# Two quads of the last seven units summed on ScalarE and GpSimd, and the interest's bias folded into the first layer's shift

## What was changed

**Two helped units.** In units 58 and 61 (`HELPED`) DVE sums only the first quad's two columns. For the other quad ACT copies the spread weights, 128x400, out of PSUM into `help_attn` (`help_copy`), POOL multiplies them by `kept` into `help_product`, and ACT sums the product of each column by a copy that accumulates (`help_sum`, two instructions). `spread_attn` and stage 1 of the layers wait for both kinds of sum.

**The bias.** `store_interest` is gone; stage 1 multiplies the attended sums directly. PE multiplies `bi` by the interest's weights of the first layer once, in unit 5 (`FOLD_AT`), into a column of `attn_ps`; ACT copies it to `fold_bias` after `relu(5)`; POOL adds it to the shift of the first layer in `constants()`, which now runs behind its second split. The first `spread_attn` waits for that copy.

**Parts and places.** The first part of the layers ends with unit 56 (228 columns; the second has 28), so its stage 1 no longer waits for unit 57, and `mean(0)` comes one unit earlier in DVE's list. `mean(1)` moves ahead of unit 57. In the last split the fourth sum of unit 59 goes between `part_a` and `rest`. On PE stage 0 of the second part moves ahead of the spread of unit 62. On ACT the dummy sigmoid moves behind the first layer's activation, and the first part's output ahead of the second part's first layer.

**Warm-ups.** MORE_WARMUPS 6 to 4, GAP_WARMUPS 4 to 2, TAIL_WARMUPS 6 to 2.

```diff
-MORE_WARMUPS = 6
-GAP_WARMUPS = 4
-TAIL_WARMUPS = 6
+MORE_WARMUPS = 4
+GAP_WARMUPS = 2
+TAIL_WARMUPS = 2
...
-PART_UNITS = UNITS - 6
+HELPED = (UNITS - 6, UNITS - 3)
+PART_UNITS = FREE_AT
...
+            for n, unit in enumerate(HELPED):
+                pool.wait_ge(help_copied, n + 1)
+                wait(pool, help_summed, 2 * n)
+                pool.tensor_tensor(help_product[:, :, :], help_attn[:, :, :], kept[:, (2 * unit + 1) % KEPT_SLOTS, :, :],
+                                   ALU.mult).then_inc(help_multiplied, 1)
...
+            def help_copy(n):
+                unit = HELPED[n]
+                act.wait_ge(attn_spread, unit + 1)
+                wait(act, help_multiplied, n)
+                act.activation(help_attn[:, :, :].rearrange("p v s -> p (v s)"), attn_banks(unit)[:, 1, 0:QCOLS],
+                               ACT.Copy).then_inc(help_copied, 1)
+            def help_sum(n):
+                act.wait_ge(help_multiplied, n + 1)
+                for v in range(2):
+                    col = UNIT_PAIRS * HELPED[n] + 2 + v
+                    act.activation(help_out[:, v, :], help_product[:, v, :], ACT.Copy,
+                                   accum_out=attended[:, col:col + 1]).then_inc(help_summed, 1)
...
+                if unit == FOLD_AT:
+                    act.wait_ge(fold_product, 1)
+                    act.activation(fold_bias[:, :], attn_ps[:, 1, 0:1], ACT.Copy).then_inc(fold_ready, 1)
...
-                    wait(pe, attn_summed, UNIT_PAIRS * (unit - 1 if unit > FREE_AT else unit))
+                    last = unit - 2 if unit > FREE_AT else unit - 1
+                    wait(pe, attn_summed, sums_before(last + 1))
+                    wait(pe, help_copied, helped_before(last + 1))
...
-                    pe.wait_ge(interest_ready, n + 1)
+                    pe.wait_ge(attn_summed, sums_before(pairs.stop // UNIT_PAIRS))
+                    wait(pe, help_summed, 2 * helped_before(pairs.stop // UNIT_PAIRS))
...
+                if unit == FOLD_AT:
+                    pe.wait_ge(late_landed, 16)
+                    pe.wait_ge(bias_ready, 1)
+                    pe.matmul(attn_ps[:, 1, 0:1], w1[0:EMB, 0, :], param("bi", slice(0, EMB)),
+                              start=True, stop=True).then_inc(fold_product, 1)
...
+                        pe.wait_ge(fold_ready, 1)
```

More of the change, by code:

```diff
@@ L192, in build, with helped_before, sums_before @@
         block = ctx.enter_context(nc.Block())
+        def helped_before(unit):
+            return sum(u < unit for u in HELPED)
+        def sums_before(unit):
+            return UNIT_PAIRS * unit - 2 * helped_before(unit)
         def wait(eng, semaphore, value):
@@ L294, in _ @@
                     mask(j + 2)
+                if j == 1:
+                    constants()
+            for n, unit in enumerate(HELPED):
[3 more added lines that the diff above has]
+                                   ALU.mult).then_inc(help_multiplied, 1)
         @block.scalar
@@ L351, in _ @@
                 relu(unit)
+                if unit == FOLD_AT:
+                    act.wait_ge(fold_product, 1)
+                    act.activation(fold_bias[:, :], attn_ps[:, 1, 0:1], ACT.Copy).then_inc(fold_ready, 1)
+            help_copy(0)
             exponent(LAST)
+            help_sum(0)
+            mlp_stage(0, 1)
             act.activation(table_loader[:, :], param("bo", slice(0, 1)), ACT.Sigmoid)
-            for stage in range(1, 4):
-                mlp_stage(0, stage)
+            mlp_stage(0, 2)
+            help_copy(1)
+            mlp_stage(0, 3)
+            help_sum(1)
+            mlp_stage(0, 4)
             mlp_stage(1, 1)
             mlp_stage(1, 2)
-            mlp_stage(0, 4)
             mlp_stage(1, 3)
@@ L456, in mlp_stage @@
                 if stage == 1:
[L457 removed]
+                    pe.wait_ge(attn_summed, sums_before(pairs.stop // UNIT_PAIRS))
+                    wait(pe, help_summed, 2 * helped_before(pairs.stop // UNIT_PAIRS))
                     for h in range(2):
                         rows = slice(64 * h, 64 * h + 64)
[L460 removed]
+                        product = pe.matmul(z1[:, h, pairs], w1[rows, 0, :], attended[rows, pairs],
                                             start=False, stop=True, skip_group_check=True)
@@ L543, in attended_sum @@
             def attended_sum(unit, pairs=range(UNIT_PAIRS)):
+                if unit in HELPED:
+                    pairs = range(2)
                 dve.wait_ge(attn_spread, unit + 1)
@@ L549, in attended_sum @@
                     col = UNIT_PAIRS * unit + c
-                    wait(dve, attn_summed, col - 3)
+                    if unit > 0:
+                        dve.wait_ge(attn_summed, sums_before(unit - 1) + (c + 1 if c < 2 or unit - 1 not in HELPED else 0))
                     dve.tensor_tensor_reduce(scratch[:, at, v, :], banks[:, at, v * SEQ:(v + 1) * SEQ], kept[:, q % KEPT_SLOTS, v, :],
@@ L576, in mean @@
                                   ALU.mult).then_inc(average_ready, 1)
-            def store_interest(n):
-                pairs = MLP_PARTS[n]
-                dve.wait_ge(attn_summed, pairs.stop)
-                dve.tensor_scalar(interest[:, pairs], attended[:, pairs], param("bi"), None,
-                                  ALU.add).then_inc(interest_ready, 1)
             dve.memset(warmup[:, :], 0.0).then_inc(warmup_cleared, 1)
@@ L612, in _ @@
             first = UNITS - DELAY
+            mean(1)
             attended_sum(first)
-            store_interest(0)
-            mean(1)
             attended_sum(first + 1)
             maximum(LAST)
-            attended_sum(first + 2)
+            attended_sum(first + 2, (0, 1, 2))
             invert(LAST)
@@ L628, in _ @@
                               ALU.mult, ALU.mult).then_inc(split_steps, 1)
+            attended_sum(first + 2, (3,))
             dve.wait_ge(split_steps, done + 1)
@@ L638, in _ @@
                 attended_sum(unit)
-            store_interest(1)
 def kernel(**inputs):
```

42 lines of the change are left out of this document (26 added, 16 removed).

## The computation

```python
cand = candidate_features @ Wi + bi
hist = history_features @ Wi + bi
hidden = relu((cand @ Wq)[:, None, :] + hist @ Wk)
attn = softmax(where(mask, hidden @ Wv, -1e9), axis=1)
interest = einsum('bs,bse->be', attn, hist)
avg = sum(hist * mask[:, :, None], axis=1) / lens
x = concatenate([interest, cand, avg], axis=1)
x = relu(_bn(x @ W1 + b1, g1, be1, m1, v1))     # 192 -> 128
x = relu(_bn(x @ W2 + b2, g2, be2, m2, v2))     # 128 -> 64
x = relu(_bn(x @ W3 + b3, g3, be3, m3, v3))     # 64 -> 32
return sigmoid(x @ Wo + bo)[:, 0]
```

## The kernel as it stood

| | us |
|---|---|
| median of 3 runs (211.07 to 211.45) | 211.17 |
| the profiled execution's own time | 211.21 |
| its span in the trace | 208.9 |
| PE busy | 200.3 |
| DVE busy | 176.1 |
| ACT busy | 104.9 |
| POOL busy | 62.4 |
| last load of history issued | 170.9 |

### Its profile

One profiled execution on the slowest core, in us unless ns is written; L12 is line 12 of the kernel. 1 busy time (PEld: TensorE's weight loads), 2 busy tenths in 40 slices (PEclk: granted clock), 3 DMA queues, 4 the chain that ended last, 5 costly groups with the idle time before them and its releaser, 6 DMA issues.

```text
span 208.9 us, 6364 instructions
## 1 busy us (share of the span) xinstructions
PE 200.3 (96%) x2126; PEld 76.8 (37%) x2126; DVE 176.1 (84%) x1086; ACT 104.9 (50%) x302; POOL 62.4 (30%) x112
## 2 busy tenths in 40 slices
PE   7999999999999999999999999999999999997783
PEld 3423334343433434343433334343434333343422
DVE  0458688989899898989898998989898989998890
ACT  2145455535465454555354654545553546546523
POOL 7903231506060412315060604223150606040000
PEclk9999999999999999999999999999999999999995
DMA  6999999797969797897979796988979793000000
GB/s 184 400 422 416 418 413 403 239 342 246 329 243 326 228 323 286 265 350 241 325 252 313 239 344 224 301 306 291 326 219 338 248 328 149 0 5 0 3 0 0
DMA packets 10225, 53.72 MB, mean 257 GB/s; under 512 B 1105, under 2 KB 2001, under 8 KB 10194
## 3 DMA queue, kind: packets, MB, share of 16 engines
q1 hardware_dynamic: 9906, 52.95, 71.5%
q10 hardware_dynamic: 288, 0.37, 0.6%
HBM read 53.32 MB, written 0.00 MB: 255 GB/s over the span
## 4 chain that ended last, share of the span: by engine, by line
PE 92%; DVE 5%; issue 1%; ACT 1%; DVEq 0%; ACTq 0%
PE hist_ps L396 45%; PE key_ps L411 21%; PE score_ps L422 12%; PE attn_ps L441 8%; DVE scratch L552 3%; PE score_ps L366 3%; PE hist_ps L411 0%; ACT result L334 0%; DVE kept L539 0%; PE hist_ps L460 0%; DVE attended L552 0%; PE attn_ps L480 0%; PE attn_ps L378 0%; DVE interest L581 0%; PE attn_ps L370 0%
## 5 line engine op out<-in xcount | busy, mean ns | idle before, releaser
L306 ACT ACTIVATE hidden<-key_ps,query 128x200 f32<-128x200 f32 x252 | 86.9, 427 | 53.9 <-PE key_ps L411 53.7
L539 DVE SCALAR_TENSOR_TENSOR kept<-item,lens,hist_ps 128x200 f32<-128x200 f32 x256 | 93.0, 421 | 10.2 <-PE hist_ps L396 10.2
L396 PE MATMUL hist_ps<-history,params 128*64 128x400 f32 x512 | 100.3, 512 | 0.0
L552 DVE CUSTOM_DVE_ANT_0 scratch<-attn_ps,kept 128x200 f32<-128x200 f32 x240 | 74.2, 363 | 0.5 <-PE attn_ps L441 0.5
L411 PE MATMUL key_ps<-kept,params 64*64 64x400 f32 x504 | 54.7, 505 | 0.4 <-DVE kept L539 0.2
L396 PEld LDWEIGHTS hist_ps<-history,params 128*64 128x64 f32 x512 | 31.0, 136 | 63.8 <-issue 62.8
L259 POOL TENSOR_SCALAR attn<-weights,inv_sum 128x200 f32<-128x200 f32 x15 | 6.5, 432 | 111.5 <-DVE inv_sum L567 111.5
L422 PE MATMUL score_ps<-hidden,wv_rows 128*32 128x200 f32 x512 | 25.3, 336 | 1.2 <-ACT hidden L306 1.1
L314 ACT ACTIVATE weights<-scores,neg_max 128x200 f32<-128x200 f32 x16 | 7.4, 462 | 33.8 <-DVE neg_max L561 33.8
L441 PE MATMUL attn_ps<-parts,spread 64*64 64x200 bf16 x480 | 21.9, 258 | 1.8 <-DVE parts L636 1.5
L539 DVE DVE_READ_ACCUMULATOR kept<-item,lens,hist_ps 128x1 f32 x256 | 21.9, 86 | 0.0
(11 more groups left out here) (69 smaller groups left out, 58.0 us busy)
## 6 DMA issues: line engine op xcount, KB each, us to landing
history<-history_dram SPq DMA_DIRECT2D x63, 800.0 KB, 5.3
history<-history_dram SPq DMA_DIRECT2D x2, 400.0 KB, 5.1
candT<-candidates_dram SPq DMA_DIRECT2D x1, 256.0 KB, 5.8
params<-parameters_dram SPq DMA_DIRECT2D x1, 248.5 KB, 12.4
params<-parameters_dram ACTq DMA_DIRECT2D x1, 226.5 KB, 2.5
lens_raw<-lengths_dram ACTq DMA_DIRECT2D x1, 136.0 KB, 4.2
probability<-result SPq DMA_DIRECT2D x1, 2.0 KB
```

What stands on the lines that cost most here:

```text
L306: act.activation(hidden[:, g % HID_SLOTS, v, :], banks[:, v, at * SEQ:(at + 1) * SEQ], ACT.Relu, bias=query[:, 2 * g + v:2 * g + v + 1]).t ...
L396: product = pe.matmul(hist_ps[64 * h:64 * h + 64, g % 2, 0:QCOLS], param("wi"), history[:, slot, h, 2 * at:2 * at + 2, :].rearrange("f p s ...
L539: dve.scalar_tensor_tensor(out=kept[:, g % KEPT_SLOTS, u, :], in0=item[:, :], scalar=pair_len[:, col:col + 1], in1=hist_ps[:, g % 2, u * S ...
L552: dve.tensor_tensor_reduce(scratch[:, at, v, :], banks[:, at, v * SEQ:(v + 1) * SEQ], kept[:, q % KEPT_SLOTS, v, :], 1.0, 0.0, ALU.mult, A ...
```

## Expected

PE (92% of the span) was taken to bound the stream and DVE the tail; 211.21 - 1.15 + 0.05 - 0.3 + 0.3 + 0.1 = 210.2 us, range 209.4 to 211.0, with 55% on 210.0 to 210.5.

## On the chip

The edit saved 0.62% of the run time.

| | before | after |
|---|---|---|
| median, us (20 executions each) | 211.38 (210.64 to 213.07) | 210.07 (209.57 to 211.71) |
| ratio, 95% interval | | 0.9938 (0.992 to 0.9956) |
| the profiled execution's own time | 211.21 | 210.15 |
| its span | 208.9 | 208.1 |
| time around the span | 2.3 | 2.05 |

The change makes the kernel 0.6% faster, and the whole interval lies beyond the 0.2% that a measurement can tell. The forecast was 210.2. Its sum, though, was one of the span, and the span became 0.8 shorter where the sum said 1.0; the other 0.26 of the profiled 1.06 came from the time around the span, of which the prediction said nothing. And within the span the stream came out 0.6 worse and the tail 0.4 better than forecast.

What follows compares the result with a forecast made beforehand.

Steps and rivals of the forecast that it cites:

- start (`keys(0)`): Start of PE's list: with fewer warm-ups the first whole-load projection starts at about 9.8, bound by the load; -0.3 us.
- fold: PE's stream, units 5 and 6: bias product +0.18 and first spread's wait for ACT's copy +0.13; together +0.3 us.
- `mean(0)`: Unit 60: its two DVE operations delay the masked sums, so PE's next projection waits; +0.1 us, bounds 0 and 0.2.
- tail to unit 60's spread: Last superblock: less DVE work lets the scores release the maximum, so unit 60's spread starts at 197.3, 0.95 us earlier.
- from there to stage 1: Unit 60's spread to the second part's stage 1, at 202.5 released by the helper's sums; stage 1 gains 1.15 in all.
- later chain: Serial chain behind the second part's stage 1: 28 columns instead of 24 cost +0.05 us.
- three ends: Work ahead of the second part's stage 1: PE's output product ends about 202.35, DVE's sums 202.1, helper's sums 202.5.
- "not at all": Sign that the start's forecast is wrong: a start that moves by 0.6 or not at all.
- "the start gives nothing and the fold costs in full": Rival: PE lands on the same load or first projections wait; +0.5 at most, 210.7 to 210.8 us; chance 10%.
- "the tail gains more": Rival: full clock for the second part's stage 1, helpers' sums without a read between; 0.3 to 0.5 better, 209.8; 13%.
- The helpers' rival: Rival in the tail: helpers end later, so the second part's stage 1 starts 0.4 later; 210.6 us; chance 14%.
- The clock's: Rival in the tail: clock falls and slows the first part's wide products; 213.1, 212.1 or near 211 us; chance 8%.

Runs made afterwards that it cites:

- e6: The changed kernel with `mean(0)` back in unit 60, one unit later; 210.01 us in one execution.
- e5: The changed kernel without helped units, DVE summing all columns itself; median 210.51 us, ratio to the kernel before 0.9955.
- e2: The changed kernel with ACT's copy of the folded bias ahead of `relu(5)` instead of behind it; 209.7 us in one execution.
- e7: The changed kernel with ACT's output of the first part back behind the second part's layer 2; 210.62 us in one execution.
- e4: The changed kernel with no warm-ups in the tail (TAIL_WARMUPS 0 instead of 2); 211.77 us in one execution.
- e11: The changed kernel without helped units, plus an unused GpSimd fill behind unit 62's spread; median 210.89 us, ratio to the kernel before 0.9953.
- e9: The changed kernel with `mean(0)` in unit 60, first part's output behind second part's layer 2, fold made in the tail; 209.3 us, ratio to before 0.9883.

## Review

### Why the prediction was right, and where not

| term | predicted | measured in the profiled pair |
|---|---|---|
| start (`keys(0)`) | -0.3 | -0.04 |
| fold | +0.3 | +0.49 |
| `mean(0)` | +0.1 | +0.16 (e6) |
| tail to unit 60's spread | -0.95 | -1.00 |
| from there to stage 1 | -0.2 | -0.44 |
| later chain | +0.05 | -0.05 |
| sum | -1.0 | -0.88, and 0.08 of the stream not assigned: -0.8 |
| around the span | 0 | -0.26 |

**The tail up to the last split: right, by its steps.** The maximum came 0.06 behind the scores (0.05), the spread 3.24 behind the maximum (3.3), ACT's first copy ended in ACT's wait, the table load was covered. But the credit belongs to what left DVE besides the sums: e5 without helpers keeps 0.90 of the 1.00. DVE's timeline before shows what stood between the sums of units 57 and 58:

```profile
193.08 0.34 DVE L581 TENSOR_SCALAR interest<-attended,params 128x232 f32<-128x232 f32 x1
...
193.73 0.37 DVE L552 CUSTOM_DVE_ANT_0 scratch<-attn_ps,kept 128x200 f32<-128x200 f32 x1
```

By the step of 0.286 unit 58's first sum could have followed at 192.96; it came at 193.73, behind `store_interest` and `mean(1)`: 0.77. In e5 nothing stands there, and the maximum comes 2.71 behind unit 57's spread instead of 3.49, 0.78 less. With helpers it is 2.61. The prediction named these steps beside the two sums (0.57); they alone were 0.77 of the 0.9.

**From there to stage 1: size and releaser wrong.** The prediction let the helper's sums end at 202.5, and said that stage 1 being released by PE's own products would show it wrong. That is what came. Its three ends were worked out on the old stream; the new one is 0.69 later, and shifted by that they read 203.04 for PE's output product, 202.79 for DVE and 203.19 for the helper's sums. The trace has 202.97, 202.72 and 202.60. So only the helper's end failed, by 0.6. Its sums, priced at 0.57 each by the exponential, follow one another after 0.35 with the read inside and are done 0.79 after the first began (1.15): 0.36. The other 0.23 is that they began earlier: ACT's activation of layer 3 started 0.1 earlier than worked out, and the row of the first sum starts 0.09 before that activation's row ends. That the copy took 0.48 instead of 0.62 gave nothing here: the multiply was over at 201.64, before ACT was free at 201.81. What then comes last is the product that the prediction had named right behind. DVE's wait for unit 62 was put at 0.4 and was 0.14 (200.15 to 200.29). Of the 1.44 that stage 1 gained on unit 57's spread, 1.18 is there without helpers (12.26 to 11.08 in e5); their own part is 0.26. The multiply was right (1.03 for 1.0). Against the 0.57 of two sums in VectorE's list, 0.286 each, it is 1.8 times as long. The prediction's 1.5 set the row of 0.567 against the duration of one VectorE row, 0.37; by the step of 0.286 that row gives 2.0. The Trainium skill, GPSIMD Engine Reference, section Engine selection, says about 2 for two inputs; by the steps the trace agrees (1.8 and 2.0), though VectorE's operation also sums.

**The fold: mis-sized.** The product was right (0.18 in e2). The wait was put at 0.13 from the copy's 0.172; what was left out is the way from ACT's copy to PE's first spread: of the wait the chain gives 0.07 to the copy and 0.25 to no operation, so it cost 0.31. The sign that the prediction named, `key` products of unit 6 0.3 later relative to those of unit 4, came as 0.34 (5.36 instead of 5.02); but the product stands ahead of both, so by the prediction's own terms only the 0.13 of the wait should have shown there.

**The start: right in what releases, wrong in price.** The two cuts were priced at 0.8 on PE's list, and PE's small work came 0.38 earlier: the four warm-ups left took 1.52 where six had taken 1.76, so two less gave 0.24 and not 0.4, and the two of the gap about 0.16. The projection then waited for the load, as forecast. The term took the landing of one execution as fixed; it was 0.2 later here, and `keys(0)` moved by 0.04: nearly the "not at all" that the prediction had named as a sign of being wrong.

**The later chain.** The prediction had ACT's output of the first part over before layer 1's input; it was not, and that costs 0.10 (e7). Stage 1's own product gave more than that back: 0.41 at the granted clock of 1.00 in 203 to 204, before 0.63 with a clock that fell in that stretch. The window of the kernel after:

```profile
203.00:204.00 1.00, 0.34 (x5) 0.23 (x5) 0.00 (x0) 0.91 (x2) 0.00 (x0) 1.00 0.00 0
```

**The rivals.** Two of them came at once: "the start gives nothing and the fold costs in full" (+0.45 of its 0.5) and "the tail gains more" (0.39, between its 0.3 and 0.5). They nearly cancel, and that the time came out within 0.15 of the forecast is luck, owed to this and to 0.26 around the span. The helpers' rival did not come. The clock's did not come in the profiled execution, but it was near: it came in e4, and in e11, with two warm-ups, the clock fell just before 202 and slowed the output product.

### What to carry over

Work that is helped off an engine is worth only the distance to the next chain: two quads less brought 0.26 us at stage 1 and 0.1 at the end in the one pair of traces, since the first part's layers and then ACT's list stood right behind. A wait that is added between engines costs the operation and its release; here the release (0.25) was the larger, and moving the producer ahead of the work in front of it, or into an existing wait, took it back. A price read from one execution can be that execution's: six warm-ups took 1.76 and 2.05. Compare executions from marks inside the trace and look at the time around the span too, because start and end each move by as much as such a change is worth.

### What the runs showed of the hardware

- The same first whole load, issued at 2.7, landed after 6.7 to 8.0 us in the profiled executions of these kernels, and `keys(0)` moved from 10.96 to 12.30 with it and with PE's pace at the start. This is wider than any single term of the sum.
- The granted clock fell in the tail at different times although PE had nearly the same work: counted from unit 57's spread at 10.4 in e11 (0.96 in 201 to 202, 0.50 from 202), 11.4 in e9, 11.9 in the change, 13.0 in e7. In e11 the output product of the first part took 1.37 instead of 0.92, and stage 1 came 11.37 behind that spread instead of e5's 11.08. The four slowest of the changed kernel's 20 executions, 210.44 to 211.71, are the four with a mean granted clock of 0.985 or 0.986; the others have 0.987 to 0.993.
- The time around the span was 1.97 to 2.15 us in every execution with helped units, about 2.4 in most without.
